# Stacks in four transfers, the second mixer tile by tile, and the routed sum under the dense expert, in a four-layer kernel

**Trace summary.** One profiled execution on the slowest core, in us unless ns is written; L12 is line 12 of the kernel. 1 busy time (PEld: TensorE's weight loads), 2 busy tenths in 40 slices (PEclk: granted clock), 3 DMA queues, 4 the chain that ended last, 5 costly groups with the idle time before them and its releaser, 6 DMA issues. The chain is left out here.

```text
span 1986.4 us, 28555 instructions
## 1 busy us (share of the span) xinstructions
PE 1494.8 (75%) x8025; PEld 1007.3 (51%) x8025; DVE 985.0 (50%) x2763; ACT 516.2 (26%) x1305; POOL 545.5 (27%) x762
## 2 busy tenths in 40 slices
PE   4988485288888885999974533995888888789990
PEld 3766364154555453566644422553556556556550
DVE  4767433276767664111114763223776867542223
ACT  1111032034444443222220000332333333112330
POOL 1233301755575624000013563001123132200006
PEclk9978598589989887899995555997877877689995
DMA  7867543122332323111124111335001010000324
GB/s 242 283 222 275 175 120 95 60 95 85 97 104 87 104 66 102 43 44 48 45 86 136 37 48 53 86 94 169 19 22 34 24 38 20 30 11 22 96 86 132
DMA packets 148966, 180.52 MB, mean 91 GB/s; under 512 B 16241, under 2 KB 133201, under 8 KB 148689
## 3 DMA queue, kind: packets, MB, share of 16 engines
q1 hardware_dynamic: 77040, 88.49, 14.8%
q10 hardware_dynamic: 59488, 56.64, 8.2%
q0 software_dynamic: 12288, 33.57, 5.2%
HBM read 97.11 MB, written 81.53 MB: 90 GB/s over the span
## 5 line engine op out<-in xcount | busy, mean ns | idle before, releaser
L2046 PE MATMUL ps<-ffn_w,work 128*128 (+1 forms) x908 | 338.6, 506 | 10.4 <-DVE work L2153 4.8
L262 PE MATMUL ps<-ident,work 128*128 128x128 f32 x536 | 124.0, 321 | 222.8 <-DVE work L249 111.6
L2158 DVE TENSOR_TENSOR work<-work,ps 128x176 f32<-128x176 f32 (+3 forms) x172 | 72.7, 423 | 323.1 <-ACT work L2092 323.1
L2065 PE MATMUL ps<-ffn_w,work 128*128 (+3 forms) x798 | 216.3, 390 | 2.2 <-ACT work L2102 1.4
L2046 PEld LDWEIGHTS ps<-ffn_w,work 128*128 128x128 f32 x908 | 163.5, 195 | 106.6 <-issue 77.8
L262 PEld LDWEIGHTS ps<-ident,work 128*128 128x128 f32 x536 | 68.0, 155 | 287.2 <-issue 164.6
L982 ACT ACTIVATE ffn_w<-ps 128x512 f32<-128x512 f32 x256 | 147.2, 597 | 180.4 <-PE ps L883 172.9
L254 POOL TENSOR_TENSOR work<-work,half 128x1 f32<-128x1 f32 x144 | 79.9, 563 | 395.7 <-DVE work L243 345.2
L1073 DVE TENSOR_REDUCE work<-ps 128x4 f32<-128x1024 f32 (+1 forms) x160 | 156.7, 998 | 56.7 <-PE ps L870 54.8
L2092 ACT ACTIVATE work<-ps 128x176 f32<-128x176 f32 (+3 forms) x172 | 66.3, 386 | 353.3 <-PE ps L2046 323.5
L1892 POOL DMA_INDIRECT slot_x<-xn,slots x128 | 128.0, 1000 | 100.2 <-DVE slots L1865 44.7
(11 more groups left out here) (227 smaller groups left out, 2515.6 us busy)
## 6 DMA issues: line engine op xcount, KB each, us to landing
work<-slot_x SPq DMA_DIRECT2D x156, 128.0 KB, 2.3
slot_y<-work ACTq DMA_DIRECT2D x156, 128.0 KB, 2.5
slot_x<-work ACTq DMA_DIRECT2D x17, 1024.0 KB, 6.5
slot_y<-work ACTq DMA_DIRECT2D x17, 1024.0 KB, 8.8
work<-qk_parts SPq DMA_DIRECT2D x128, 96.0 KB
ffn_w<-in_up SPq DMA_DIRECT2D x16, 512.0 KB, 4.3
ffn_w<-in_down SPq DMA_DIRECT2D x56, 128.0 KB, 5.1
qk_parts<-work SPq DMA_DIRECT2D x16, 384.0 KB, 3.0
```

Source lines behind the costliest of these rows:

```text
L262: mm = nc.tensor.transpose(ps[:, bank, at + k * P:at + (k + 1) * P], src[:, k * P:(k + 1) * P], ident[:])
L2046: mm = nc.tensor.matmul(ps[:, bank, 0:n], xT[u][:, k, :], w, start=(k == 0), stop=(k == KC - 1))
L2065: mm = nc.tensor.matmul(ps[:, Y + u, 0:D], hT[u][0:n, k, :], w, start=(k == 0), stop=(k == len(cs) - 1))
```

**Timings so far.**

| what | value |
|---|---|
| time, median of 3 (lowest to highest) | 1987.17 us (1977.24 to 1991.88) |
| profiled execution: time, span | 1988.23 us, 1986.4 us |
| mean granted TensorE clock | 0.829 of full speed |
| busy share of the span: TensorE, DVE, ScalarE, GpSimd | 75%, 50%, 26%, 27% |
| layer 2, mixing stage: begins; four groups; experts begin | about 1037; 1067 to 1217; 1237 us |
| layer 3: dense expert; finish stage (chain of waits) | about 1748 to 1822; 1941.1 to 1986.4 us |
| bytes moved by DMA | 180.52 MB, 91 GB/s on average |

**Task.**

```python
x = x + tanh(g_xattn[0]) * linear_attention(norm(x), ctx)      # layer 0, 16 heads
x = x + tanh(g_ffn[0]) * routed_ffn(norm(x))                   # hidden 128
x = x + tanh(g_xattn[1]) * softmax_attention(norm(x), ctx)     # layer 1, rotary, 8 heads
x = x + tanh(g_ffn[1]) * routed_ffn(norm(x))                   # hidden 512
# layer 2
K = sigmoid(decay)
xs = einsum('btd,ed->bte', ctx, W_in) + b_in
s_t = K * s_(t-1) + xs_t                                       # a scan over the context
summary = mean_t(s_t @ W_out.T + b_out)                        # one row a batch
y = norm(x) + summary
x = x + tanh(g_xattn[2]) * (norm(y) * gamma + beta)
x = x + tanh(g_ffn[2]) * routed_ffn(norm(x))                   # hidden 176
x = x + tanh(g_xattn[3]) * softmax_attention3(norm(x), ctx)    # layer 3, 32 heads in 8 groups
x = x + tanh(g_ffn[3]) * (routed_ffn(norm(x)) + dense(norm(x)))   # hidden 176; dense 352
```

**Change tried.** In layer 1 the stacks have 72 rows (all nine products of the parts) and come in four transfers a half instead of seven; rows 72 to 95 are zero, the score product runs over rows 0 to 95, and the rows for the maxima (96, 97) need no zeros before. The ones beside them come by DMA once. The parts have two buffers, are stored as two transfers a tile, one half step later in the queue. In layer 2 the weighted sum over the context moves into layer 0, where the context is loaded once more as a whole; the rest is one pipeline over tiles in place of the four groups. In layer 3 the routed experts run first; the dense expert follows, and the gathers, sums and output stores of finish are done beside it. The last routing group of two tiles is split into single tiles.

```diff
...
 SLOT_TILES = TOP * B * L // P + E - 1
 REGION = B * L
 SLOT_ROWS = E * REGION + E * P
-ROUTE = ((0, 4), (4, 4), (8, 4), (12, 2), (14, 1), (15, 1))
-SENDS = {4: (0, 1), 5: (2, 3), 8: (4, 5), 9: (6, 7), 12: (8, 9), 13: (10, 11), 14: (12, 13), 15: (14,)}
-WORK = 14760
+ROUTE = ((0, 4), (4, 4), (8, 4), (12, 1), (13, 1), (14, 1), (15, 1))
+SENDS = {4: (0, 1), 5: (2, 3), 8: (4, 5), 9: (6, 7), 12: (8, 9), 13: (10, 11, 12), 14: (13,), 15: (14,)}
+WORK = 14960
 LN_EPS = 1e-5
 LIN_EPS = 1e-6
 HIDDEN = (128, 512, 176, 176)
...
                             load_ctx(j)
                         e, k = j // 2, j % 2
                         sp.dma_start(up_view(1)[:, e, k, :], d["up1"][e, k * P:(k + 1) * P, :]).then_inc(ffn_w_in.up(), 16)
+                        if j == 4:
+                            sp.dma_start(pick_last, d["pick"]).then_inc(ctx_all_in.up(), 16)
+                            sp.dma_start(ctx_all, d["ctx"].rearrange("t p n -> p t n")).then_inc(ctx_all_in.up(), 16)
                     load_ffn_down(sp, 1, range(LATE_EXPERTS))
 
                 @block.gpsimd
...
                             project_out(i - 1)
                         if there(i - 2):
                             turn_out(i - 2)
+                        if T - 2 <= i <= T:
+                            sum_context(range(T)[(i - T + 2) * 6:(i - T + 3) * 6])
+                        if i == T + 1:
+                            turn_context()
+
+                    def sum_context(tiles):
+                        if 0 in tiles:
+                            pe.wait_ge(proj_out.sem, proj_out.at(2 * T))
+                            pe.wait_ge(ctx_all_in.sem, ctx_all_in.at(2))
+                            pe.wait_ge(ctx_weighed.sem, ctx_weighed.at(1))
+                        for t in tiles:
+                            mm = nc.tensor.matmul(ps[0:B, KV, 0:D], selector[:, B - 2 - 2 * t:2 * B - 2 - 2 * t], ctx_all[:, t, :],
+                                                  start=(t == 0), stop=(t == T - 1))
+                        if T - 1 in tiles:
+                            mm.then_inc(ctx_summed.up(), 1)
+
+                    def turn_context():
+                        pe.wait_ge(ctx_taken.sem, ctx_taken.at(1))
+                        pe.wait_ge(gate_step.sem, gate_step.at(2 * T))
+                        for k in range(KC):
+                            mm = nc.tensor.transpose(ps[:, GATE, k * B:(k + 1) * B], summed[0:B, k * P:(k + 1) * P], ident[0:B, 0:B])
+                        mm.then_inc(ctx_turned.up(), 1)
 
                     pe.wait_ge(consts_in.sem, consts_in.at(len(consts)))
                     pe.wait_ge(att_w_in.sem, att_w_in.at(5))
...
                             take_turned_out(i - 2)
                         if there(i):
                             blank_slots(i)
+                        if i == T - 8:
+                            nc.scalar.activation(keep, col("decay"), ACT.Exp, scale=-1.0).then_inc(keep_made.up(), 1)
+                        if i == T:
+                            act.wait_ge(ctx_summed.sem, ctx_summed.at(1))
+                            nc.scalar.copy(summed[0:B], ps[0:B, KV, 0:D]).then_inc(ctx_taken.up(), 1)
+                        if i == T + 2:
+                            act.wait_ge(ctx_turned.sem, ctx_turned.at(1))
+                            nc.scalar.copy(ctx_sum[:].rearrange("p k b -> p (k b)"), ps[:, GATE, 0:KC * B])
                         if i == T - 4:
                             for slot in (slot_x, slot_y):
                                 act.dma_start(slot[E * REGION:SLOT_ROWS].rearrange("(t p) d -> p t d", p=P),
...
                         if there(i - 1):
                             leave(i - 1)
                             leave_apply(i - 1)
+                        if i == T - 6:
+                            weigh_context()
+
+                    def weigh_context():
+                        n = [0]
+
+                        def then(ins):
+                            n[0] += 1
+                            ins.then_inc(step.up(), 1)
+                            dve.wait_ge(step.sem, step.at(n[0]))
+
+                        dve.wait_ge(keep_made.sem, keep_made.at(1))
+                        dve.wait_ge(ctx_all_in.sem, ctx_all_in.at(2))
+                        nc.vector.memset(selector, 0.0)
+                        then(nc.vector.tensor_scalar(keep, keep, 1.0, None, ALU.add))
+                        then(nc.vector.reciprocal(keep, keep))
+                        then(nc.vector.tensor_copy(geo_in, keep.to_broadcast([P, L])))
+                        then(nc.vector.tensor_tensor_scan(geo, geo_in, ones[:, 0:L], 0.0, ALU.mult, ALU.add))
+                        then(nc.vector.tensor_reduce(total, geo, AX.X, ALU.add))
+                        nc.vector.tensor_scalar(ctx_bias[:], col("b_in", 0, 2), total, None, ALU.mult)
+                        then(nc.vector.tensor_tensor(geo_in, geo, pick_last, ALU.mult))
+                        then(nc.vector.tensor_reduce(decay_sum, geo_in, AX.X, ALU.add))
+                        nc.vector.tensor_scalar(selector[:, B - 2:B], col("batch_of", 0, 2), decay_sum, None, ALU.mult
+                                                ).then_inc(ctx_weighed.up(), 1)
 
                     nc.vector.memset(zeros, 0.0).then_inc(blank.up(), 1)
...
             m_parts = carve(2 * P).bitcast(BF16).rearrange("p (u r t) -> p u r t", u=2, r=2)
             v_aug = carve(2, 2, 2, 4, 2, 32)
             inv, inv_wide, attn = carve(2 * H1), carve(D), carve(2, D)
-            KS = 8 * C1
+            KP = 3 * 3 * C1
+            KS = 96
             KM = KS + 2
+            LOADS = 4
             TURNED, PV, PROJ, MISC = 3, 5, 6, 7
...
                     sp.dma_start(wo, d["wo1"]).then_inc(att_w_in.up(), 16)
                     sp.dma_start(pick_sum, d["pick_sum1"]).then_inc(att_w_in.up(), 16)
 
+                    sp.wait_ge(blank.sem, blank.at(2))
+                    sp.dma_start(k_space[KS:KM], d["one_rows"]).then_inc(att_w_in.up(), 16)
+
                     def load_ctx_k(j):
                         sp.wait_ge(k_projected.sem, k_projected.at(j))
...
 
                     def put_parts(j):
                         sp.wait_ge(split_step.sem, split_step.at(10 * j + 10))
-                        sp.dma_start(qk_parts[j % 2].rearrange("s r b c (h t) -> (b c h) s r t", h=H1), parts
-                                     ).then_inc(parts_out.up(), 16)
+                        for b in range(2):
+                            sp.dma_start(qk_parts[j % 2, b].rearrange("s r c (h t) -> (c h) s r t", h=H1), parts[b * L:(b + 1) * L, j % 2]
+                                         ).then_inc(parts_out.up(), 16)
 
                     def load_stacks(h):
                         j, b, u = h // 2, h % 2, h % 4
-                        sp.wait_ge(parts_out.sem, parts_out.at(j + 1))
+                        sp.wait_ge(parts_out.sem, parts_out.at(2 * j + 2))
                         sp.wait_ge(turned_scored.sem, turned_scored.at(8 * upto(h - 3, HALVES)))
-                        q_of, k_of = qk_parts[j % 2, 0, :, b], qk_parts[j % 2, 1, :, b]
-                        sp.dma_start(q_stack[0:24, u].rearrange("p h t -> p (h t)"),
-                                     q_of[0].unsqueeze(0).to_broadcast([3, C1, H1 * D])).then_inc(stack_in[u].up(), 16)
-                        sp.dma_start(q_stack[24:48, u].rearrange("p h t -> p (h t)"),
-                                     q_of[1].unsqueeze(0).to_broadcast([3, C1, H1 * D])).then_inc(stack_in[u].up(), 16)
-                        sp.dma_start(q_stack[48:64, u].rearrange("p h t -> p (h t)"),
-                                     q_of[2].unsqueeze(0).to_broadcast([2, C1, H1 * D])).then_inc(stack_in[u].up(), 16)
-                        sp.dma_start(k_stack[0:24, u].rearrange("p h t -> p (h t)"), k_of).then_inc(stack_in[u].up(), 16)
-                        sp.dma_start(k_stack[24:48, u].rearrange("p h t -> p (h t)"), k_of).then_inc(stack_in[u].up(), 16)
-                        sp.dma_start(k_stack[48:64, u].rearrange("p h t -> p (h t)"), k_of[0:2]).then_inc(stack_in[u].up(), 16)
-                        sp.wait_ge(blank.sem, blank.at(1))
-                        sp.dma_start(no_max[KS:KM, u], d["zero_rows"]).then_inc(stack_in[u].up(), 16)
+                        q_of, k_of = qk_parts[j % 2, b, 0], qk_parts[j % 2, b, 1]
+                        for r in range(3):
+                            sp.dma_start(q_stack[3 * C1 * r:3 * C1 * (r + 1), u].rearrange("p h t -> p (h t)"),
+                                         q_of[r].unsqueeze(0).to_broadcast([3, C1, H1 * D])).then_inc(stack_in[u].up(), 16)
+                        sp.dma_start(k_stack[0:KP, u].rearrange("p h t -> p (h t)"),
+                                     k_of.rearrange("r c n -> (r c) n").unsqueeze(0).to_broadcast([3, 3 * C1, H1 * D])
+                                     ).then_inc(stack_in[u].up(), 16)
 
                     def half_step(g):
```

(269 more changed lines are left out.)

268 lines of the change are left out of this document (63 added, 205 removed).

**Estimate beforehand.** Four places change, each with its own limit: TensorE idle at the end, layer 2's serial passes, layer 1's wait for stacks, layer 0's context cost. 1987 - 26 - 48 - 17 + 6 - 3 = 1899 us, between 1868 and 1930 us.

**Effect.** Faster: a run takes 5.6% less time than it did.

The changed kernel takes 1870.55 us (median of 4 runs, 1869.07 to 1874.63) against 1982.2 us (4 runs, one more than in the table above): ratio 0.9438, 95% interval 0.9387 to 0.9488. The forecast was 1899 us with a range of 1868 to 1930 us. The profiled execution took 1874.63 us, with a span of 1872.8 us and a mean granted clock of 0.841.

A forecast was written before the change was run, and what follows sets the result against it.

The forecast's parts named there:

- Layer 2: Mixing stage of layer 2: a pipeline over tiles replaces four groups taking 150 us, and the head gets shorter; net -48 us.
- The total of the pipeline: Layer 2 mixing: about 118 us with waits over 20 bodies, an estimate, where the four groups took 150 us.
- The slow outcome that the prediction named: Layer 2's in-order queues loop at 13 us a body, 260 us; 2 MB stall layer 0 by 20 us: about 2070 us; slower 0.02.
- The head: Start of layer 2: TensorE's 20.2 us wait for weights queued behind the context, and 64 context products, both leave the stage.
- The end: Last stage, 45 us: gathers and adds go under layer 3's dense expert, less tail and opened tables and sends; net -26 us.
- The 4 us of tail: End of the kernel: of the last stage's 45 us, some 4 us should stay after the dense expert.
- the 15 us for opened tables and sends: Layer 3: slot tables and last sends, hidden under the dense expert before, become open as in layer 2; about 15 us back.
- Layer 1: Stacks in four transfers, not seven, behind a store no longer holding the queue: some 17 us of TensorE's 24.4 us wait won.
- Layer 0: Layer 0 pays for the context: 2 MB more load, 16 products and a chain of small DVE operations; +6 us.
- The finer routing groups: Splitting the last routing group into single tiles: -3 us.

**Why the prediction held, and where its sum was wrong.**

The time, 1870.55 us, lies in the forecast range, near its lower edge; the sum's terms were off in both directions.

The main cause of the measured gain is the mixing stage of layer 2, 57 us: it went from 196.9 to 139.7 us, and with the old layer 2 put back alone it took 196.4 us again and the kernel 1939.4 us. The second is the end, 40.5 us: with the new order of layer 3 alone the kernel before went from 1986.6 to 1946.0 us.

Layer 2 (48 us forecast). The total of the pipeline was sized well: 118 us over 20 bodies was forecast, and from the first sum to the barrier's first event the trace shows 116 us (1031.75 to 1148 us). That an even 5.9 us a body came out is partly luck, for the bodies are not alike. In those with sends GpSimd sets the pace (9.2 to 10.5 us with two gathers and four scatters, of which VectorE waits 5.2 to 5.6 us for the inverse root behind the scatters); full bodies without sends take 5.2 to 5.8 us, and in them VectorE waits at most 0.8 us for the root. The slow outcome that the prediction named, 13 us in every body, did not come (its terms add up to some 2061 us, not 2070). The head was worth more than the prediction left for it, 16 us (48 less the step from 150 to 118). The old head lasted 34.4 us, the new one 12.6, so 21.8 us less; with the context summed at the head again, and the pipeline kept, the stage took 154.0 us, so 14.3 of them hang on where the sum is.

The end (26 us forecast, 40.5 measured). Two terms were too dear. The 4 us of tail were not there: the dense expert took 73.4 us before and after, output stores included. And the 15 us for opened tables and sends were read from the idle gap ahead of layer 2's experts, most of which is the barrier's wait for GpSimd's last scatters; that wait stood ahead of the dense expert too (7.2 us in both traces). What the new order adds is the difference, 5.0 us (121.6 to 126.6): the routed stage now starts with tables and a last send, and the first product of an expert comes 9.6 us after the barrier instead of 5.2.

Layer 1 (17 us forecast, 7.3 between the two traces). This is the step that failed: "four transfers instead of seven, behind a store that no longer holds the queue, should win some 17 us" of TensorE's wait for its stacks, and the time was to fall by as much because ScalarE waits for TensorE all along.

The wait fell by less. In the running pipeline, over 260 us that begin equally late after the first exponential, it was 24.4 us before and 15.5 us after; over the whole stage 43.9 and 36.8 us, for the changed kernel has one wait of 10.9 us at the start. With the old stacks put back alone the two figures were 21.2 and 38.1 us. And what fell came back at another place: the exponentials on ScalarE waited less for TensorE and more for the maxima, which go through DRAM in a transfer of their own. Their idle time in the stage, first before, then after:

```profile
  PE ps L883: 172.9, 143
  DMA max_rows<-work: 5.7, 5
...
  PE ps L951: 165.4, 138
  DMA max_rows<-work: 16.1, 8
```

The wait for the maxima was 3.7 to 8.2 us in three kernels with the old stacks and 15.7 to 19.5 us in three with the new ones. Why the new stacks make it longer was not tried. So the period of a half did not get shorter: from the first to the last exponential the old stacks took 360.5 to 362.5 us, the new ones 363.0 to 371.4 us. What the new stacks gave came from the fill of the pipeline: the first exponential came 57 to 58 us after the barrier instead of 68 to 70. Together that is some 7 us of the stage (445.5 to 452.5 us in three kernels with the new stacks, 452.8 to 456.7 us in three with the old). With the old stacks put back alone the kernel took 1883.3 us against 1870.6.

The number of transfers was not what made the stacks late. The trace of the changed kernel shows 3 packets of 4096 bytes under way at a time, 160 ns each, and a DMA share of 0.20 of 16 engines while TensorE waited, so 144 packets of a half need 48 steps of 160 ns, about 8 us, of a period of some 11.3 us. In these rows of the changed kernel the share stays at 0.2 and TensorE stands still:

```profile
574.80:575.80 1.00, 0.87 (x6) 0.56 (x6) 0.43 (x2) 0.22 (x1) 0.93 (x3) 1.00 0.20 82
575.80:576.80 1.00, 0.77 (x5) 0.39 (x5) 0.28 (x2) 1.00 (x4) 0.86 (x2) 1.00 0.18 70
576.80:577.80 1.00, 0.00 (x0) 0.00 (x0) 0.94 (x3) 0.63 (x2) 0.91 (x2) 1.00 0.21 73
577.80:578.80 1.00, 0.66 (x6) 0.60 (x7) 0.83 (x2) 0.00 (x0) 0.83 (x2) 1.00 0.25 65
578.80:579.80 1.00, 1.00 (x12) 0.35 (x14) 0.82 (x4) 0.60 (x1) 0.69 (x2) 0.52 0.18 74
```

The sources of all these transfers begin with a dimension of three copies. With the stacks' rows in another order, so that each transfer's leading dimension is 8, up to 8 packets were under way, the waits for stacks in the running pipeline vanished, the wait for the maxima fell to 6.5 us, and layer 1 took 396.3 us, 49 less, although it then had six transfers a half and not four. The Trainium skill says this outright, on the page "DMA: Bandwidth & Descriptors", under "Rules for kernel authors": an outermost dimension smaller than 16, such as a leading broadcast of c copies, confines a transfer to at most c engines. Here the trace agrees, with 3 packets under way for 3 copies and up to 8 for 8 rows.

Layer 0 (6 us slower forecast). The load of the context and its 16 products cost nothing that the stage shows: without the start-up of 10.9 us its attention took 220.8 to 223.7 us with them in three kernels, and 222.8 and 225.8 us in two that had the same routing groups and no context there. The finer routing groups gave about what was forecast, 2.6 us in layer 3's attention alone: 390.1 and 390.2 us with the old groups, 386.9 to 388.0 us with the new ones in five kernels.

So the sum came within 1.5% although its terms were off: the end and layer 2 gave 24 us more than forecast and layer 0 did not get 6 us slower, while layer 1 gave some 10 us less. That these errors partly cancelled is luck.

Open: layer 1 with the very same code took 445.5, 452.5 and 445.7 us in three kernels. These 7 us lie in the running pipeline, most of them as longer busy time at a lower clock: from the first exponential to the end of the last, TensorE was busy for 313.3 us at 0.87 in the longest of the three and for 308.0 us at 0.89 in the changed kernel. What sets the clock apart was not tried.

**What to carry to other kernels.**

When a load comes late, look at the DMA share while the engine waits, before counting transfers: a steady 0.2 of 16 engines is about three engines, and here the leading dimension of the transfers, three copies, told why. Reordering the stacks' rows alone took the changed kernel from 1870.6 to 1825.7 us; fewer transfers, with all that came with them, had been worth some 7 to 13 us. When a wait gets shorter, look whether the next engine waits as long for something else: here it did, for the maxima, and the period stayed. A stage in which TensorE is idle can be laid whole under one that TensorE fills, and is then priced at the difference of the gaps at both ends, not at a whole gap read elsewhere. A pipeline that fills one in-order queue with transfers ahead of a small operation, as GpSimd's sends ahead of the inverse root, pays for them in the bodies that have them.

**What the hardware showed beyond that.**

In layer 1 shorter waits of TensorE came with faster products. With the stacks' rows reordered, 24.5 us less idle came with 23.5 us less busy time for the same products, at a mean granted clock of 0.95 instead of 0.89. Less idle time alone did not do it: between the kernel before and the changed one it fell by 4 us, from 59.6 to 55.5, and the busy time grew by 7 us, at 0.89 instead of 0.92. The stretch from the first to the last exponential of the kernel before:

```profile
406.00:766.00 360.00, 300.40 (x2570) 187.79 (x2571) 244.78 (x544) 167.83 (x326) 202.53 (x291) 0.92 0.27 87
```

In the rows of the changed kernel shown under layer 1 above, the clock falls from 1.00 to half speed at about 578.8 us, right behind the wait for the stacks. How long and how often TensorE has to stand still for that was not measured.

The experts of layer 0 took 96.7 to 97.5 us in the three kernels that sum the context in layer 0, and 99.8 to 100.5 us in the four that do not, with the same instructions in that stage. The mean granted clock there, 0.91 to 0.93, does not tell the two groups apart. This was not followed up.
